# Six places instead of three for split weight tiles in the front part, and a first product by halves of its inner dimension

### What is the reference?

```python
x = x + _L0_xcond_ref(cond_1024, _layernorm(x), ctx_1024, W, U)   # block 1
x = x + _L0_ffn_ref(_layernorm(x), ...)                           # block 2: narrow MLPs
x = x + _L1_xcond_ref(_layernorm(x), cond_1024[:, None, :], ctx_1024, ...)  # block 3: attention, cross attention, GLU
x = x + _L1_ffn_ref(_layernorm(x), ...)                           # block 4: experts

def _L0_xcond_ref(q, k, v, W, U):
    fac1 = jnp.einsum('bsd,de->bse', k, W)
    fac2 = jnp.einsum('bd,de->be', q, U)[:, None, :]
    t = jnp.tanh(fac1 + fac2)
    s = jnp.einsum('bsd,bse->bde', v, t)
    attn = jax.nn.softmax(s, axis=0)          # over the batch
    out = jnp.einsum('bsd,bde->bse', v, attn)
    return out
```

### Which lines change?

The split tiles of the front part get six places: the three of before, and three in a part of `parts` that is filled only later, by the high and low parts of the last weight pieces. The store semaphores become six, ScalarE waits for a place only from the seventh tile on, and before it splits the piece that overwrites the new places, it waits for their stores. Group 0's first product is done with its inner index `k` outermost: all four outputs of `k = 0` after the first scaling, then those of `k = 1` after the second. It accumulates in two banks, each opened by one start flag. Two semaphores of the biases are merged into others.

```diff
+        CR = 6
+        tile_stored = [sem(f"tile_stored{r}") for r in range(CR)]
...
+        cut_flat = tile_flat + [parts[:, 8 * W + r * 4 * DK * P:8 * W + (r + 1) * 4 * DK * P] for r in range(CR - NR)]
+
         def cut_parts(i):
-            return tile_flat[i % NR][:, 0:2 * DK * P], tile_flat[i % NR][:, 2 * DK * P:4 * DK * P]
+            return cut_flat[i % CR][:, 0:2 * DK * P], cut_flat[i % CR][:, 2 * DK * P:4 * DK * P]
...
             def store_cut(i):
                 sp.wait_ge(tile_cut, i + 1)
-                sp.dma_start(cut_tiles[i], as_f32(tile_flat[i % NR])).then_inc(tile_stored[i % NR], 16)
+                sp.dma_start(cut_tiles[i], as_f32(cut_flat[i % CR])).then_inc(tile_stored[i % CR], 16)
...
             def tile_hi(i):
                 act.wait_ge(rawt_loaded[i % RT], 32 * (i // RT + 1))
-                if i >= NR:
-                    act.wait_ge(tile_stored[i % NR], 16 * (i // NR))
+                if i >= CR:
+                    act.wait_ge(tile_stored[i % CR], 16 * (i // CR))
                 act.activation(cut_parts(i)[0], raw_tile[i % RT], ACT.Copy).then_inc(cut_hi, 1)
 
             def piece_hi(j):
                 act.wait_ge(raw_in[j % 4], 16 * (j // 4 + 1))
+                if j == 8:
+                    for r in range(NR, CR):
+                        act.wait_ge(tile_stored[r], 16 * (CUTS // CR))
                 act.activation(pieces[j][1], staged[j], ACT.Copy).then_inc(raw_hi, 1)
...
+                def l0_first():
+                    for k in range(DK):
+                        pe.wait_ge(attn_scaled, k + 1)
+                        for l in two:
+                            for t in range(BT):
+                                last = pe.matmul(bank[x1_bank(0, l)][:, t * D:(t + 1) * D],
+                                                 ctxT[:, k, l * S + t * P:l * S + (t + 1) * P],
+                                                 attn[:, (l * DK + k) * D:(l * DK + k + 1) * D], start=(k == 0 and t == 0),
+                                                 stop=(k == DK - 1 and t == BT - 1), skip_group_check=True)
+                            if k == DK - 1:
+                                last.then_inc(x1_done, 1)
...
                 front_pe(pe)
-                for l in two:
-                    l0_out(0, l)
+                l0_first()
                 embeddings(pe, (0,))
```

More of the change, by code:

```diff
@@ L212, in build @@
         emb_done = sem("emb_done")
-        bias_turned = sem("bias_turned")
-        bias_saved = sem("bias_saved")
         RT = 4
@@ L218, in build @@
         tile_cut = sem("tile_cut")
-        tile_stored = [sem(f"tile_stored{r}") for r in range(NR)]
+        CR = 6
+        tile_stored = [sem(f"tile_stored{r}") for r in range(CR)]
         raw_in = [sem(f"raw_in{i}") for i in range(4)]
@@ L535, in front_pe @@
             pe.wait_ge(setup_small, 16 * SMALL)
-            pe.transpose(bank[7][:, 0:BIASES], bias_rows, ident[0:BIASES, 0:BIASES]).then_inc(bias_turned, 1)
+            pe.transpose(bank[7][:, 0:BIASES], bias_rows, ident[0:BIASES, 0:BIASES]).then_inc(emb_done, 1)
             turn_ctx(pe, 0, 0)
@@ L561, in embeddings_saved @@
         def embeddings_saved(dve):
-            dve.wait_ge(emb_done, 2)
-            dve.wait_ge(bias_saved, 1)
+            dve.wait_ge(emb_done, 3)
+            dve.wait_ge(dve_own, GT * G + 1)
             for n in range(3):
@@ L628, in reciprocal @@
                 dve.reciprocal(col_k[k], bank[2 + k][:, 0:D]).then_inc(dve_own, 1)
-                dve.wait_ge(dve_own, GT * G + k + 1)
+                dve.wait_ge(dve_own, GT * G + k + 2)
                 scaled(dve, k)
-            dve.wait_ge(bias_turned, 1)
-            dve.tensor_copy(bias_columns[:, :], bank[7][:, 0:BIASES]).then_inc(bias_saved, 1)
+            dve.wait_ge(emb_done, 1)
+            dve.tensor_copy(bias_columns[:, :], bank[7][:, 0:BIASES]).then_inc(dve_own, 1)
             reciprocal(0)
@@ L887, in _ @@
                 front_sp(sp)
-                for r in range(NR):
-                    sp.wait_ge(tile_stored[r], 16 * (CUTS // NR))
+                for r in range(CR):
+                    sp.wait_ge(tile_stored[r], 16 * (CUTS // CR))
                 for g in range(G):
@@ L1031, in gelu_of @@
                     if g == 0 and u == 0:
-                        act.wait_ge(bias_saved, 1)
+                        act.wait_ge(dve_own, GT * G + 1)
                     n, f = UNITS * g + u + 1, u % NF
@@ L1180, in l0_out @@
                         pe.wait_ge(attn_scaled, DK * (g + 1))
-                    elif g:
+                    else:
                         pe.wait_ge(x1_added, 2 * g + 1)
@@ L1185, in l0_out @@
                             at = ((GB * g + l) * DK + k) * D
-                            last = pe.matmul(bank[x1_bank(g, l)][:, t * D:(t + 1) * D],
+                            last = pe.matmul(bank[6][:, t * D:(t + 1) * D],
                                              ctxT[:, k, l * S + t * P:l * S + (t + 1) * P], attn[:, at:at + D],
```

### Where does the old version spend its time?

How to read it: one execution, slowest core, us unless ns; L and a number is a source line. 1 busy time by engine, 2 the same in 40 slices (tenths; PEclk the granted TensorE clock), 3 DMA queues, 4 the chain that set the end, 5 groups by cost and what they waited for, 6 DMA issues and landing times. The chain is left out here.

```text
span 2547.3 us, 50871 instructions
## 1 busy us (share of the span) xinstructions
PE 2392.5 (94%) x19638; PEld 2139.2 (84%) x19638; DVE 1784.3 (70%) x4774; ACT 1499.6 (59%) x4485; POOL 511.2 (20%) x467
## 2 busy tenths in 40 slices
PE   8879999999999999999999999999999925899997
PEld 6668888889888988898898889888988925899997
DVE  5578787677777777777787777777777676455552
ACT  3456676676667666766666676667667500344442
POOL 5330112012001200110120012001200100556653
PEclk9879999999999999999999999999999955899998
DMA  8833244224322532343244225323532410333331
GB/s 272 278 100 108 84 131 146 97 84 158 126 85 90 174 117 84 109 141 125 84 151 134 89 85 174 117 84 96 162 100 92 133 50 17 114 95 109 99 77 21
DMA packets 124844, 292.50 MB, mean 115 GB/s; under 512 B 11238, under 2 KB 65722, under 8 KB 124602
## 3 DMA queue, kind: packets, MB, share of 16 engines
q1 hardware_dynamic: 116924, 278.76, 33.7%
q0 software_dynamic: 7680, 10.49, 2.4%
HBM read 262.96 MB, written 26.25 MB: 114 GB/s over the span
## 5 line engine op out<-in xcount | busy, mean ns | idle before, releaser
L1061 ACT ACTIVATE arena<-bank,nmx 128x256 f32<-128x256 f32 x1024 | 480.8, 486 | 30.4 <-DVE nmx L1503 27.4
L1067 ACT ACTIVATE arena<-bank 128x512 f32<-128x512 f32 x464 | 255.2, 596 | 284.1 <-PE bank L1282 282.4
L1252 PE MATMUL bank<-parts 128*128 128x256 f32 x3072 | 411.5, 284 | 2.5 <-DVE parts L1498 2.5
L1252 PEld LDWEIGHTS bank<-parts 128*128 128x128 f32 x3072 | 387.2, 192 | 3.9 <-DVE parts L1498 2.9
L1503 DVE TENSOR_REDUCE nmx<-bank 128x2 f32<-128x512 f32 x512 | 330.7, 681 | 29.0 <-PE bank L1273 27.2
L1512 DVE TENSOR_SCALAR arena<-arena,rrec 128x256 f32<-128x256 f32 x1024 | 324.9, 360 | 17.9
L1290 PE MATMUL bank<-arena 128*64 128x256 f32 x2048 | 277.5, 392 | 8.5 <-ACT arena L1072 4.7
L920 POOL TENSOR_SCALAR veps<-aggr 128x2 f32<-128x2 f32 (+1 forms) x56 | 13.4, 239 | 1350.1 <-DVE aggr L1469 1127.8
L1282 PE MATMUL bank<-ident,arena 128*128 128x128 f32 x2048 | 280.6, 280 | 1.6 <-DVE arena L1512 1.6
L1273 PEld LDWEIGHTS bank<-parts 64*128 64x128 f32 x3072 | 197.7, 186 | 91.9 <-issue 84.6
L1508 DVE RECIPROCAL rrec<-rsum 128x2 f32<-128x2 f32 x512 | 84.7, 165 | 249.9 <-ACT arena L1061 249.0
(11 more groups left out here) (282 smaller groups left out, 3680.7 us busy)
## 6 DMA issues: line engine op xcount, KB each, us to landing
parts<-cut_tiles SPq DMA_DIRECT2D x384, 512.0 KB, 3.4
cut_tiles<-parts SPq DMA_DIRECT2D x24, 512.0 KB, 5.6
attn<-in_L_ffn_wd_dram SPq DMA_DIRECT2D x8, 1024.0 KB, 5.6
attn<-in_L_ffn_wg_dram SPq DMA_DIRECT2D x7, 1024.0 KB, 5.0
attn<-in_L_ffn_wu_dram SPq DMA_DIRECT2D x7, 1024.0 KB, 9.5
xg<-in_x_dram SPq DMA_DIRECT2D x12, 512.0 KB, 6.2
ctx_nat<-in_ctx_dram SPq DMA_DIRECT2D x12, 512.0 KB, 4.6
out_dram<-z SPq DMA_DIRECT2D x8, 512.0 KB, 5.0
```

The lines of the kernel that those rows point to most:

```text
L1061: last = act.activation(probs[N % 2][u][:, t, :], bank[u][:, t * S:(t + 1) * S], ACT.Exp, bias=nmx[:, u, t:t + 1], accum_out=rsum[:, u, t: ...
L1067: act.activation(pT[u][:, :, :], bank[2 + u][:, :].rearrange("p (k q) -> p k q", k=BT), ACT.Copy).then_inc(pT_saved, 1)
L1252: last = pe.matmul(b[:, w * S:(w + 1) * S], tile[i][:, w, k, :], src[j][:, k, cols], start=(k == 0 and n == 0), stop=(k == DK - 1 and n == 2))
```

### How long did it take before?

| what | value |
|---|---|
| median of 3 runs | 2545.05 us (2544.14 to 2549.91) |
| profiled execution | 2549.31 us, span 2547.3 us |
| mean granted TensorE clock | 0.959 |
| TensorE busy | 2392.5 us (94%) |
| VectorE, ScalarE busy | 1784.3 us (70%), 1499.6 us (59%) |
| span from 20 to 94 us (the eight groups of the front) | TensorE busy 67.81 of 74.00 us, DMA share 0.96, 316 GB/s |
| from 94 to 106 us | TensorE busy 9.72 of 12.00 us, DMA share 1.01, 333 GB/s |

### What did the forecast say?

The prediction saw the change acting only in the first 160 us or so, in a chain crossing engines before the attention slots; 7.4 us from the front's end and 2 from the loop gave 2536 us, 9 less, range 2531 to 2541.

### Faster or slower?

The edit hardly moved the run time (-0.31%).

The changed kernel took 2538.01 us (median of 12 runs, 2535.96 to 2540.66), the kernel before 2546.74 us in the same comparison (median of 12 runs, 2539.42 to 2549.91). The medians differ by 8.7 us. The ratio is 0.9969, with a 95% interval of 0.9960 to 0.9978, which is 7.9 us less, with 5.6 to 10.2 us inside the interval. 2536 us and 9 us less had been forecast. The profiled execution has a span of 2535.0 us, 12.3 us under the one of before.

A forecast was written before the change was run, and what follows sets the result against it.

The forecast's parts named there:

- The term of 7.4 us for the end of the front: From the column sums to the end of group 0's first product: product ends at 117.8 instead of 125.25 us.
- the term of 2 us for the loop: ScalarE's 24.9 us of waits on stores and TensorE's stalls behind them: perhaps 1 to 5 us back, 2 taken.
- a term that the forecast put at nothing: Behind the first 160 us or so: nothing later is touched, so a gain ahead of it should stay whole.
- the reciprocal right after the sums: VectorE's second reciprocal starts at about 113.3 us instead of 116.0, as six places remove the wait: 2.7 us.
- the first half hidden: First half of group 0's first product needs only the first scaling and fits into TensorE's wait: 1.9 us.
- the second half at full clock: Second half of group 0's first product starts at about 115.9 us and takes 1.9 us more at full clock.
- The outcome on the other side: Tighter loads and stores make context and input transfers late, TensorE's clock falls more often: about 2551 us; slower by over 0.2%: 0.03.
- its reason for caution: In the loop, DMA engines are nearly always busy and the same bytes must move, so only 2 us were taken.

The follow-up runs named there:

- the light loads: The full change, but raw weight tiles from the fifth on loaded with 16 of 128 partitions only; 2536.87 us in one run.

### Why was the prediction right, and where it was not?

**The sum, the sign and the range.** 2536 us had been forecast, 9 us less than before; 2538.01 us was measured, against 2546.74 us in the same comparison: 8.7 us less by the medians, 7.9 us by the ratio of 0.9969 (0.9960 to 0.9978). The term of 7.4 us for the end of the front held; the term of 2 us for the loop did not. That the total came so near is in part luck: the 2 us of the loop are missing, and a term that the forecast put at nothing seems to have added to the gain, as the kernel before ran at a lower clock in most of its executions (below).

**The main cause.** The kernel is faster because VectorE no longer stands in front of the second reciprocal, at the cut of the last weight tile, waiting for ScalarE, which waited for a store. With that, and with the first half of group 0's product run during the reciprocal, the stretch from the end of the column sums to the end of the product fell from 11.99 to 4.57 us, by 7.4 us, and the chain behind it (add, norm, narrow MLP, norm) moved ahead as a block: 31.9 us from the product's end to the first attention product, before and after. The forecast of this term was 7.4 us, and its steps held: the reciprocal right after the sums, the first half hidden, the second half at full clock in about 1.9 us (1.99 measured). Of the 7.4 us, 4.5 are waiting that is gone: 2.7 by the earlier reciprocal, 1.8 by the half that runs meanwhile. The other 2.95 us are the clock, as the undivided product took 6.64 us at 0.55 before, and 3.69 us at full clock in another kernel.

**What each part gave.** With the six places for split weight tiles alone, and the product undivided, that stretch took 6.36 us and the kernel 2541.23 us against 2547.26; with the product by halves alone, and three places as before, it took 8.57 us and the kernel 2546.11 us. So, in one trace each, the places are worth 5.6 us there, the halves 3.4 alone, and 1.8 us on top of the places. By the times the places alone gave a ratio of 0.9974 (0.9961 to 0.9986), the halves alone none that is clear, 0.9992 (0.9977 to 1.0006).

**The six places were not needed for it.** With three places and the product by halves, and only VectorE's order changed so that the reciprocal comes ahead of the last cut, the kernel took 2538.88 us against 2547.26, ratio 0.9965 (0.9955 to 0.9975), and the stretch 4.56 us. ScalarE still waited 5.76 us for the last place, without effect. So it was not the wait itself that cost, but that it stood ahead of the reciprocal in VectorE's program. With that reordering alone, in the kernel before, the time was 2541.10 us against 2549.99, ratio 0.9962 (0.9948 to 0.9976).

**The step that failed: 2 us from the loop.** The prediction took 2 us back from ScalarE's waits on stores in the eight groups. Measured from the first context product to the start of the column sums it was 76.02 us before and 76.30 us after: nothing. Up to the eighth context product there was a gain, 86.21 - 20.10 = 66.11 us instead of 89.31 - 21.87 = 67.44, and 66.24 us with the places alone. It was given back at once, since TensorE then waited 3.56 us for the last of the small loads, instead of 1.40. When that wait was moved behind the first half of the sums in the changed kernel, a wait of 3.01 us for the context transfer stood in its place, and only 1.25 us came back. In the loop itself the 24.9 us of waits for stores had turned into 14.1 us of waits for raw tiles; one stall of TensorE, of 2.35 us before, was still there with 2.67 us, and the slow product behind it took 5.38 us where it had taken 5.24. With an eighth of the bytes in the raw loads 11.3 us of those waits stayed, and the sums started 4.0 us sooner.

The forecast had looked at ScalarE's waits and at TensorE's stalls, and by these traces neither set the end of the loop. In two of the kernels with three places that stall was there (2.55 and 2.36 us), but the product behind it ran at full clock in 3.69 us, and the sums still started only after 76.14 and 77.03 us. In all seven kernels that have the wait for the small loads ahead of the sums, TensorE had done its other work and stood 1.4 to 3.8 us until the last of them was there. SyncE, which starts the transfers, is at it with no pause of over 0.2 us from 73.6 us on before and from 72.4 us on after the change until past the start of the sums, and it came to that load 69.56 and 70.88 us behind the first context product. The prediction gave busy DMA engines as its reason for caution, which is part of it: with the light loads that issue came at 67.94 us. But SyncE had no pause there either, while the DMA share was 0.67 from 73 to 92 us. That the number of transfers to start holds the loop is read from these traces, and no run tested it by itself.

**The outcome on the other side** that had been named was transfers that come late and a clock that falls more often, with about 2551 us. In the eight groups it did not happen: the clock from 60 to 92 us was 0.95 in both kernels. Right behind them it did on a small scale: after the longer wait for the small load the clock stood at 0.57 from 92 to 96.4 us, where it had been 0.96 from 92 to 97.8 us before the change, and the first context transposes took 1.11 us instead of 0.66. The sums took about as long as before, 15.48 and 15.37 us, as the clock had been low at their start before the change too (0.55 from 97.8 to 101 us).

**What stays open.** The profiled spans differ by 12.3 us, of which 1.8 us lie ahead of the first context product, in code that was not changed, and 3.5 us behind the first attention product, where no edited line runs either. In the eight traces the latter stretch took 2390.2 us for the kernel before, 2390.7 us with the halves alone, and 2386.7 to 2388.9 us in the six others. The two longest are those of the two kernels in which the reciprocal stands behind a cut that waits for a store, and each has, in the 1800 us behind that product, two windows of 10 us in which the clock was 0.83 or 0.84; of the six others one has one such window. The clocks of the single executions say the same: it was 0.960 or less in 22 of 33 executions of the kernel before and in 6 of 10 with the halves alone, and 0.961 or more in all 42 of the other six kernels. At a clock of 0.962 the kernel before took 2541.0 to 2542.7 us, at 0.959 it took 2548.0 to 2553.0 us. So a part of the gain is probably time at the lower clock that is no longer lost, and not all of it need lie in the stretch of 7.4 us. Whether and how a late reciprocal brings on a low clock hundreds of us later, these traces do not show.

This leaves the size for the reordering alone open as well. The medians gave 8.9 us, the ratio 9.7 us (6.1 to 13.3), and the stretch in its one trace 4.2, where its product ran in part at the lower clock and took 5.15 us instead of 3.69.

### What carries over to other kernels?

A wait for a free buffer costs nothing on the engine that has slack, and everything where an engine's program puts it ahead of a link of the serial chain. Look there first: moving the chain's instruction ahead of the side work can give what more buffers give, and takes no memory. A product that waits for two inputs of different ages can start on the older one, which fills the idle time; expect little from more buffers in a loop whose DMA engines, or the engine that starts their transfers, are busy throughout, as the wait only moves to the next transfer. And compare the clock of many executions before a difference between two traces is put down to scatter.

### What did the runs show of the hardware?

**The same idle time, two clocks.** Ahead of group 0's undivided product TensorE was idle for 2.67 us in two kernels, after 15 to 16 us of back-to-back sums. In one the clock stood at 1.00 for the last 12 us of the sums and in the gap, and the product ran at 1.00 in 3.69 us. In the other it was 0.79 from 102 to 106 us, 1.00 for the last 9 us of the sums, and 0.83 in the second half of the gap; it then stood at 0.60 for the first 3.7 us of the product, which took 5.15 us. The loop has the same: the sixth context product, behind a stall of TensorE, took 5.38 us after one of 2.17 us, and 3.69 us after one of 2.55 us. So between 2.17 and 2.67 us the length of one idle gap did not settle the level. Behind 3.06 us of idleness the next product ran at 0.50, behind 5.35 us at 0.55. The Trainium skill, TensorE: Matmul & The Clock Gate (Part 1: The HAM clock gate), says that the gate knows two levels, that they follow how busy the array has been recently, and that the same kernel can have different numbers of slow matmuls from run to run. By that page the scatter is to be expected, and these traces agree, with 3.69 against 5.15 us behind the same gap.

**The rate of one core's DMA engines.** They moved 423 GB/s, loads and stores together, from 111.70 to 114.40 us of the changed kernel. The Trainium skill, DMA: Bandwidth & Descriptors (Where 436 GB/s comes from), gives about 358 GB/s, a stack's 716 GB/s divided by two cores, as what binds transfers between HBM and SBUF, and 435 GB/s as the ceiling of the ports. With one core running, this trace shows more than the first figure and less than the second; the measurement decides here.
